# Gate, mix and two later layer norms of a windowed-attention block regrouped into fused VectorE operations

### Which function is being tuned?

```python
local = _local_attention(heads(q), heads(k), heads(v))
...
remote = lat_out @ rout_w + rout_b
remote_h = remote.reshape(B, S, N_HEADS, HEAD_DIM).transpose(0, 2, 1, 3)
gate = jax.nn.sigmoid(local @ gl_w + remote_h @ gr_w)
mixed = gate * local + (1.0 - gate) * remote_h
...
x = x + ga * attn_out
h = _layernorm(x, axis=-1) * (1 + cb) + sb
x = x + gb * _L0_ffn_ref(h, ...)   # its last step: (y - mu) * rsqrt(var + 1e-05) * ln_g + ln_b
```

### What was edited?

The remote projection now has 17 columns a head (16 channels and the gate's column, with its sign turned), laid out as the local output is. One VectorE product gives the local output and its gate column; one GpSimd subtraction gives the difference and, in column 16 of each head, the gate's argument. ScalarE takes tanh of half of it, and VectorE forms `(tanh + 1) * dif` and `0.5 * that + remote`. In both later norms VectorE does `(x - mean) * scale` and `* rstd + shift` as two scalar-tensor-tensor operations, and GpSimd's scale, shift and final sum are gone.

```diff
-        rem = sb("rem", [P, RING, D + H])
+        rem = sb("rem", [P, RING, H, HD + 1])
...
# GpSimd
             def difference(t):
                 pool.wait_ge(local_ready, done(t))
                 pool.wait_ge(rem_ready, done(t))
-                pool.wait_ge(dg_ready, done(back(t, 1)))
-                pool.tensor_tensor(heads(dif[:, :]), local[:, :, :], heads(rem[:, t[1] % RING, 0:D]), ALU.subtract)\
-                    .then_inc(dif_ready, 1)
+                pool.wait_ge(tg_ready, done(back(t, 1)))
+                pool.wait_ge(th_ready, done(back(t, 1)))
+                pool.tensor_tensor(dif[:, :, :], local[:, :, :], rem[:, t[1] % RING, :, :], ALU.subtract).then_inc(dif_ready, 1)
-            def scale2(t):     # h2a = h2n * c1
-            def shift2(t):     # h2 = h2a + s1
-            def scale3(t):     # ya = h3 * g3
-            def finish(t):     # y = ya + ux
...
# ScalarE
-            def gate_exp(t):
-                act.wait_ge(z_ready, done(t))
-                act.wait_ge(g1_ready, done(back(t, 1)))
-                act.activation(ez[:, :], z[:, :], ACT.Exp, scale=-1.0).then_inc(ez_ready, 1)
+            def gate_tanh(t):
+                act.wait_ge(dif_ready, done(t))
+                act.wait_ge(tg_ready, done(back(t, 1)))
+                act.activation(th[:, :], dif[:, :, HD], ACT.Tanh, scale=0.5).then_inc(th_ready, 1)
...
# VectorE
-            def gate_local(t):
-                dve.tensor_tensor(zl[:, :], heads(p_misc[:, :], 32)[:, :, HD], srec[:, :], ALU.mult).then_inc(zl_ready, 1)
             def local_out(t):
                 dve.wait_ge(srec_ready, done(t))
                 dve.wait_ge(dif_ready, done(back(t, 1)))
-                dve.tensor_tensor(local[:, :, :], heads(p_misc[:, :], 32)[:, :, 0:HD], bc(srec[:, :], HD), ALU.mult)\
+                dve.tensor_tensor(local[:, :, :], heads(p_misc[:, :], 32)[:, :, 0:HD + 1], bc(srec[:, :], HD + 1), ALU.mult)\
                    .then_inc(local_ready, 1)
-            def gate_sum(t):   # z = zl + rem[gate columns]
-            def gate_one(t):   # g1 = ez + 1
-            def gate_recip(t): # gate = 1 / g1
             def gate_dif(t):
-                dve.wait_ge(gate_ready, done(t))
+                dve.wait_ge(th_ready, done(t))
                 dve.wait_ge(dif_ready, done(t))
-                dve.tensor_tensor(heads(dg[:, :]), heads(dif[:, :]), bc(gate[:, :], HD), ALU.mult).then_inc(dg_ready, 1)
+                dve.wait_ge(mixT_psum, done(back(t, 1)))
+                dve.scalar_tensor_tensor(out=heads(mix[:, :]), in0=bc(th[:, :], HD), scalar=1.0, in1=dif[:, :, 0:HD],
+                                         op0=ALU.add, op1=ALU.mult).then_inc(tg_ready, 1)
             def mix_heads(t):
-                dve.tensor_tensor(mix[:, :], dg[:, :], rem[:, t[1] % RING, 0:D], ALU.add).then_inc(mix_ready, 1)
+                dve.wait_ge(tg_ready, done(t))
+                dve.scalar_tensor_tensor(out=heads(mix[:, :]), in0=heads(mix[:, :]), scalar=0.5,
+                                         in1=rem[:, t[1] % RING, :, 0:HD], op0=ALU.mult, op1=ALU.add).then_inc(mix_ready, 1)
-            def norm2(t):      # h2n = (x1 - mean) * rstd2
-            def norm3(t):      # h3 = (h2 - mean) * rstd3
+            def scale2(t):
+                wait_apart(dve, (mv2_ready, done(t)), (h2_ready, done(back(t, 1))))
+                dve.scalar_tensor_tensor(out=h2a[:, :], in0=x1[:, t[1] % 2, :], scalar=mv2[:, 0:1], in1=per_batch(c1, t),
+                                         op0=ALU.subtract, op1=ALU.mult).then_inc(h2a_ready, 1)
+            def shift2(t):
+                wait_apart(dve, (rstd2_ready, done(t)), (h2a_ready, done(t)), (h3_ready, done(back(t, 1))))
+                dve.scalar_tensor_tensor(out=h2[:, :], in0=h2a[:, :], scalar=rstd2[:, :], in1=per_batch(s1, t),
+                                         op0=ALU.mult, op1=ALU.add).then_inc(h2_ready, 1)
+            def scale3(t):     # h3 = (h2 - mean) * g3, waits mv3 and y of the tile before
+            def finish(t):     # y = h3 * rstd3 + ux, waits rstd3, h3, ux and the store of y two tiles back
```

More of the change, by code:

```diff
@@ L103, in build @@
         brk = sb("brk", [P, 1])
-        wro = sb("wro", [P, D + H])
+        wro = sb("wro", [P, H, HD + 1])
         wo = sb("wo", [P, (B + 1) * KC * D])
@@ L147, in build @@
         loT = sb("loT", [P, P])
-        rem = sb("rem", [P, RING, D + H])
+        rem = sb("rem", [P, RING, H, HD + 1])
         ssum = sb("ssum", [P, H])
         srec = sb("srec", [P, H])
[L151 to L158, removed]
+        local = sb("local", [P, H, HD + 1])
+        dif = sb("dif", [P, H, HD + 1])
+        th = sb("th", [P, H])
         mix = sb("mix", [P, D])
@@ L165, in build @@
         rstd2 = sb("rstd2", [P, 1])
-        h2n = sb("h2n", [P, D])
         h2a = sb("h2a", [P, D])
@@ L173, in build @@
         ux = sb("ux", [P, D])
-        ya = sb("ya", [P, D])
         y = sb("y", [P, 2, D])
@@ L179, in build @@
         wv_in = y[:, :, :].rearrange("p a d -> p (a d)")
-        wo_in = rem[:, 0:2, :].rearrange("p r d -> p (r d)")[:, 0:KC * D]
+        wo_in = rem[:, 0:2, :, :].rearrange("p r h k -> p (r h k)")[:, 0:KC * D]
         p_a, p_qkv, p_misc = bank("p_a"), bank("p_qkv"), bank("p_misc")
@@ L233, in build @@
         o_psum = counted("o_psum", "PE", 2)
[L234 to L238, removed]
+        ssum_ready, srec_ready, local_ready = (counted(n, "DVE", 2) for n in ("ssum_ready", "srec_ready", "local_ready"))
+        th_ready = counted("th_ready", "ACT", 2)
+        tg_ready, mix_ready = (counted(n, "DVE", 2) for n in ("tg_ready", "mix_ready"))
         dif_ready = counted("dif_ready", "POOL", 2)
@@ L242, in build @@
         out_psum, x1_ready = counted("out_psum", "PE", 2), counted("x1_ready", "DVE", 2)
-        st2_ready, mv2_ready, ve2_ready, h2n_ready = (
-            counted(n, "DVE", 3) for n in ("st2_ready", "mv2_ready", "ve2_ready", "h2n_ready"))
+        st2_ready, mv2_ready, ve2_ready, h2a_ready, h2_ready = (
+            counted(n, "DVE", 3) for n in ("st2_ready", "mv2_ready", "ve2_ready", "h2a_ready", "h2_ready"))
         rstd2_ready, rstd3_ready = counted("rstd2_ready", "POOL", 3), counted("rstd3_ready", "POOL", 3)
[L246 to L249, removed]
+        ux_ready = counted("ux_ready", "POOL", 3)
+        st3_ready, mv3_ready, ve3_ready, h3_ready, y_ready = (
+            counted(n, "DVE", 3) for n in ("st3_ready", "mv3_ready", "ve3_ready", "h3_ready", "y_ready"))
         def done(t):
@@ L375, in _ @@
                 pool.memset(t[:], 0.0).then_inc(su_pool, 1)
-            pool.memset(rem[:, 2:4, :].rearrange("p r d -> p (r d)"), 0.0).then_inc(su_pool, 1)
+            pool.memset(rem[:, 2:4, :, :].rearrange("p r h k -> p (r h k)"), 0.0).then_inc(su_pool, 1)
             for t in (obg, c1, s1, g3, b3):
@@ L449, in add_u @@
                 pool.tensor_tensor(ux[:, :], x1[:, t[1] % 2, :], per_batch(b3, t), ALU.add).then_inc(ux_ready, 1)
-            def scale2(t):
-                wait_apart(pool, (h2n_ready, done(t)))
-                pool.tensor_tensor(h2a[:, :], h2n[:, :], per_batch(c1, t), ALU.mult).then_inc(h2a_ready, 1)
-            def shift2(t):
-                wait_apart(pool, (h2a_ready, done(t)), (h3_ready, done(back(t, 1))))
-                pool.tensor_tensor(h2[:, :], h2a[:, :], per_batch(s1, t), ALU.add).then_inc(h2_ready, 1)
-            def scale3(t):
-                wait_apart(pool, (h3_ready, done(t)))
-                pool.tensor_tensor(ya[:, :], h3[:, :], per_batch(g3, t), ALU.mult).then_inc(ya_ready, 1)
-            def finish(t):
[L468 to L471, removed]
             def slot(t, stages):
@@ L487, in slot @@
                     part3(k)
-                if D:
-                    scale2(d)
                 if C:
                     difference(c)
-                if D:
-                    shift2(d)
                 if T:
@@ L500, in slot @@
                     mask(m, 3)
-                if D:
-                    scale3(d)
-                    finish(d)
                 if A:
@@ L536, in _ @@
             act.dma_start(wrv[:, :, :], rkv_w[:, LD:2 * LD].rearrange("(k p) n -> p k n", p=P)).then_inc(loaded_w, 16)
-            act.dma_start(wro[0:LD, 0:D], rout_w).then_inc(loaded_w, 16)
-            act.dma_start(wro[LD:LD + 1, 0:D], rout_b).then_inc(loaded_w, 16)
+            act.dma_start(wro[0:LD, :, 0:HD], rout_w.rearrange("p (h k) -> p h k", k=HD)).then_inc(loaded_w, 16)
+            act.dma_start(wro[LD:LD + 1, :, 0:HD], rout_b.rearrange("p (h k) -> p h k", k=HD)).then_inc(loaded_w, 16)
             act.dma_start(brq[:, :], rq_b).then_inc(loaded_w, 16)
@@ L622, in remote @@
                 act.wait_ge(dif_ready, done(back(t, RING)))
-                act.activation(rem[:, t[1] % RING, :], p_qkv[:, 0:D + H], ACT.Copy).then_inc(rem_ready, 1)
-            def gate_exp(t):
-                act.wait_ge(z_ready, done(t))
-                act.wait_ge(g1_ready, done(back(t, 1)))
```

(72 more changed lines are left out.)

### What did one profiled run look like?

One profiled execution on the slowest core, in us unless ns is written; L12 is line 12 of the kernel. 1 busy time (PEld: TensorE's weight loads), 2 busy tenths in 40 slices (PEclk: granted clock), 3 DMA queues, 4 the chain that ended last, 5 costly groups with the idle time before them and its releaser, 6 DMA issues. The chain is left out here.

```text
span 629.9 us, 21526 instructions
## 1 busy us (share of the span) xinstructions
PE 549.4 (87%) x6447; PEld 422.1 (67%) x6447; DVE 570.6 (91%) x2318; ACT 483.0 (77%) x1062; POOL 496.4 (79%) x756
## 2 busy tenths in 40 slices
PE   2659999999979999999979999999979999999851
PEld 2257677777757677777767677777767777777630
DVE  5759999999979999999979999999979999999943
ACT  1658788888869788888878888888867888888830
POOL 3357788888868788888868788888868789888885
PEclk9969999999989999999999999999989999999975
DMA  8373000000000000000000000000000000000000
GB/s 279 117 275 130 3 2 3 10 11 10 11 15 10 11 4 9 10 11 10 11 16 10 10 10 11 11 10 3 11 15 10 10 11 10 11 10 11 10 10 17
DMA packets 12772, 18.33 MB, mean 29 GB/s; under 512 B 1925, under 2 KB 10718, under 8 KB 12510
## 3 DMA queue, kind: packets, MB, share of 16 engines
q1 hardware_dynamic: 10764, 15.43, 7.0%
q10 hardware_dynamic: 1874, 1.31, 0.8%
HBM read 12.52 MB, written 4.22 MB: 27 GB/s over the span
## 5 line engine op out<-in xcount | busy, mean ns | idle before, releaser
L1199 DVE CUSTOM_DVE_ANT_0 junk<-p_x,cst 128x256 bf16<-128x256 f32 x448 | 164.7, 413 | 0.9
L590 ACT ACTIVATE pr<-p_y 128x512 f32<-128x512 f32 x232 | 132.2, 600 | 18.7 <-PE p_y L823 17.8
L417 POOL TENSOR_TENSOR rstd<-ve,half 128x1 f32<-128x1 f32 x104 | 56.8, 555 | 47.1 <-DVE ve L1119 47.1
L407 POOL TENSOR_SCALAR_AFFINE_SELECT pr<-pr 128x512 f32<-128x512 f32 x132 | 86.7, 659 | 7.8 <-ACT pr L590 6.8
L802 PE MATMUL p_x<-kst,qst 96*128 96x128 bf16 x512 | 83.1, 220 | 0.0
L823 PE MATMUL p_y<-qst,kst 112*128 112x128 bf16 x528 | 81.2, 218 | 0.2
L411 POOL TENSOR_SCALAR_AFFINE_SELECT pr<-pr 128x512 f32<-128x512 f32 x116 | 80.8, 697 | 0.0
L822 PE MATMUL p_y<-qst,kst 112*128 112x128 bf16 x464 | 73.9, 220 | 5.0 <-DVE qst L1219 4.2
L801 PE MATMUL p_x<-kst,qst 96*128 96x128 bf16 x448 | 75.1, 221 | 1.5 <-DVE mx L1199 0.7
L581 ACT ACTIVATE qst<-p_x 96x1024 bf16<-96x1024 bf16 x66 | 67.3, 1020 | 4.4 <-PE p_x L780 2.4
L837 PE MATMUL p_pv<-pr,vp 128*18 128x128 f32 x1984 | 68.3, 278 | 1.6 <-POOL pr L411 1.6
(11 more groups left out here) (163 smaller groups left out, 1643.4 us busy)
## 6 DMA issues: line engine op xcount, KB each, us to landing
out_y<-y SPq DMA_DIRECT2D x32, 128.0 KB, 1.7
x_all<-in_x SPq DMA_DIRECT2D x1, 3072.0 KB, 17.7
pr<-in_wmod SPq DMA_DIRECT2D x1, 1024.0 KB, 10.3
cst<-in_consts SPq DMA_DIRECT2D x1, 1024.0 KB, 5.0
row<-in_rows SPq DMA_DIRECT2D x1, 816.0 KB, 7.4
x_all<-in_x SPq DMA_DIRECT2D x1, 768.0 KB, 6.7
wqk<-in_qkv_w ACTq DMA_DIRECT2D x1, 512.0 KB, 3.8
pr<-in_wmod SPq DMA_DIRECT2D x1, 512.0 KB, 5.3
```

What stands on the lines that cost most here:

```text
L407: ins = pool.affine_select(out=own, in_=own, compare_op=ALU.is_ge, fill=0.0, base=-1, pattern=[[0, 4], [1, P]], channel_multiplier=-1)
L590: act.activation(pr[:, 2 * i:2 * i + 2, :, :], src, ACT.Exp).then_inc(exp_done[i], 1)
L1199: ins = dve.tensor_tensor_reduce(scr, p_x[i % 2][:, at:at + 2 * P], smask, 1.0, -3.0e38, ALU.add, ALU.max, mx[:, h:h + 1])
```

### How long did it take before?

| | before |
|---|---|
| time, median of 3 runs | 631.23 us (631.13 to 631.7) |
| the profiled execution's own span | 629.9 us |
| VectorE (DVE) busy | 570.6 us, 91%, 2318 instructions |
| TensorE (PE) busy | 549.4 us, 87% |
| GpSimd (POOL) busy | 496.4 us, 79%, 756 instructions |
| ScalarE (ACT) busy | 483.0 us, 77%, 1062 instructions |

### Did it help?

Faster: a run takes 1.6% less time than it did.

| | before | after |
|---|---|---|
| time, median of 4 runs | 631.18 us | 622.80 us |
| range of the runs | 629.79 to 631.70 | 622.48 to 623.96 |
| ratio, 95% interval | | 0.9844 (0.9807 to 0.9882) |
| the profiled execution's own span | 629.9 us | 621.2 us |
| VectorE busy, instructions | 570.6 us, 2318 | 546.5 us, 2252 |

The kernel is faster: by 8.4 us (1.3%) going by the two medians, by 1.6% going by the ratio of the runs, whose interval takes in both. The span is 8.7 us shorter, VectorE is busy 24.1 us less and GpSimd 81.3 us less: most of what was shed does not show.

A forecast was written before the change was run, and what follows sets the result against it. VectorE was taken to bound the steady slot; 0.4 us a slot from its operations plus about 0.05 from fewer GpSimd collisions, over some 34 slots, made 15 us: 631.2 - 15 = 616 us, range 604 to 629.

The forecast's parts named there:

- four small operations of VectorE: Gate sum (0.528 us), plus-one (0.640), gate's reciprocal (0.242) and gate column's own product (0.167) leave each slot: 1.58 us.
- VectorE bounds the slot: Steady loop: VectorE, busy 17.23 of 17.50 us, sets the pace; removing its work shortens the slot until TensorE binds.
- The stretch of 17.50 us: Steady part of the loop, taken as one slot: VectorE busy 17.23 us, TensorE 16.78, ScalarE and GpSimd 15.11 each.
- VectorE gains 0.2 to 0.8 us a slot, taken as 0.4: VectorE per slot: 1.58 us of gate operations removed, two operations from GpSimd add 0.8 to 1.4 us.
- the sum: Whole kernel: 0.45 us a slot over some 34 slots makes 15 us, so 631.2 - 15 = 616 us.
- some 34 equal slots: Whole loop: a gain of 0.45 us in each of some 34 slots makes 15 us, most of which should show.
- GpSimd's relief: GpSimd sheds four operations, leaving fewer collisions and removing short VectorE waits: about 0.05 us more a slot.
- the two extra VectorE operations: Second shift and final sum, moved from GpSimd to VectorE, add between 0.8 and 1.4 us a slot.
- a longer wait for the gate: ScalarE before the tanh: 0.74 us idle lengthens by perhaps half a microsecond, two more operations standing ahead in the chain.
- ScalarE's slack: ScalarE's 2.4 us of slack in a slot takes up part of the longer wait for the gate.
- The path to slower: Six two-operand VectorE operations collide with GpSimd, held exponentials starve TensorE: 0.25 us a slot lost, about 640 us; slower 0.11.
- TensorE's room of 0.7 us: Steady slot: TensorE, busy 16.78 of 17.50 us, binds only after 0.7 us; the 0.45 us gain lies inside.

### Why was the prediction right in direction and range, and its size half met?

The main cause of the measured 8.4 us: VectorE, which bounds the steady slot of the kernel before (busy 16.67 of 16.87 us), is busy 0.79 us less (15.88), and the slot falls to 16.56. The gate's part of the change brings it: four small operations of VectorE are gone, and the gated difference is shorter. With the gate and mix changed alone and the norms as before the kernel had a ratio of 0.9852 (0.9804 to 0.9900) to before, the whole change 0.9844 (0.9807 to 0.9882), and VectorE was busy 15.85 and 15.88 us a slot. More than half of the shed work (0.48 of 0.79 us) is given back as waits: 0.28 before the residual, by the order in which the gate's steps stand, and 0.20 by two operations that depend on each other and stand side by side.

- **That VectorE bounds the slot, and the way is faster: right.** 616 us with a range of 604 to 629 was forecast, 622.8 measured. The stretch of 17.50 us on which this rested was not one slot; the slots before were 16.87 or 17.56 us long. The two readings taken from it, VectorE idle for 0.27 us and 0.7 us of room for TensorE, are 0.20 and 0.72 in the slot of 16.87.
- **VectorE gains 0.2 to 0.8 us a slot, taken as 0.4: right for the operations counted, too small for the whole, and the time of a slot right by luck.** From one start to the next, in the slots of 16.87 and 16.56 us, the four small operations had taken 1.41 us, and the four operations of the two norms take 0.97 us more than two did: 0.44 in all. But VectorE shed 0.79, as operations that the sum had left at their old size became shorter too: over the whole span the gated difference went from 772 to 475 ns and the first norm's operation, which the change does not touch, from 738 to 517. Within a pass, six slots (the second to the seventh) took 102.7 us before on average and 99.9 after, 0.47 us each, next to the 0.45 of the forecast. That they agree is luck: more was shed, and waits gave part of it back. The average also mixes 0.31 us in the slots of 16.87 us and 1.00 in those of 17.56.
- **That the gain can be counted over some 34 equal slots: wrong, and this is where the sum fails in its arithmetic.** The sum had 15 us. The four passes gained 11.3 us inside (24 slots), where 0.45 each makes 10.8; the rest, for which the sum had over 4, lost 2.6: the drain after the last full slot gained 3.8 us; from the start to the second residual 1.1 was lost, and 5.3 in all where one pass follows another. That makes the span's 8.7 us. The slot across the second of the three changes of pass took 21.8 us against 18.7; over all eight kernels that were profiled, the two slots around such a change took between 34.8 and 38.8 us, so part of that loss is scatter of a single profile, and which part is left open.
- **That GpSimd's relief is worth 0.05 us: wrong.** With four idle GpSimd operations put back where the old ones stood, the same VectorE instructions were busy 17.09 instead of 15.88 us a slot, and the kernel took 1.0147 (1.0091 to 1.0203) of before. So the two extra VectorE operations did not raise VectorE's busy time over that of the gate changed alone (15.88 against 15.85 us): with GpSimd relieved, others became shorter. It is no fixed credit: with the norms changed alone and the old gate kept, VectorE was busy 17.44 us a slot, and the kernel 2.5% slower (1.0207 to 1.0304). Which operations are held up changes with their place beside GpSimd: there the gate sum took 165 ns (528 before), but the gated difference 822 (772 before, 475 in the whole change) and the wide copy 985 (875 before). The two halves do not add, and no run shows more closely why.
- **That a longer wait for the gate comes to half a microsecond, part of which ScalarE's slack takes up, with nothing for it in the sum: wrong, and the largest part of what the slot gives back.** The wait before the tanh is 1.70 us where the old exponential waited 0.74, so it grew by 0.96. The local product now comes after two norm operations, the second of which waits for the first, and the sixth pair's exponentials queue behind the tanh. TensorE's output projection comes late, and VectorE waits 0.28 us a slot for it before the residual, 13.5 us in all against 4.0. With the tanh moved behind that pair of exponentials, VectorE's order untouched, the slot fell from 16.56 to 16.12 us and the kernel to 0.9662 (0.9610 to 0.9713). With the local product ahead of the two norm operations it was 16.34 us and 0.9641 (0.9603 to 0.9678).
- **A wait that the prediction did not name.** The second shift stands directly behind the product that it reads: 0.68 us from one start to the next, where an operation of that size with no such tie behind it takes 0.40. The first of the pair, whose waits are written in the same form, has no idle time before it, so the form alone is not it. With the local product put between the two, both waits went: the slot is 16.04 us and the kernel 0.9536 (0.9483 to 0.9589), 4.6% faster than before where the change as made is 1.6%.
- **The path to slower (all operations collide, exponentials starve TensorE, 640 us): its two mechanisms are real.** With GpSimd's load put back the collisions made a kernel slower than before, and the exponentials held behind the tanh did delay TensorE. In the change as made the relief of GpSimd kept the collisions small.
- **TensorE's room of 0.7 us: enough for the gain of the change.** The fastest steady slot seen, with the local product between the second norm's two operations, was 16.04 us, with TensorE busy 15.98.

### What carries over to other kernels?

Fusing on the busiest engine pays as far as its new order does not make it wait: after moving work, look at what now stands ahead of the value that another engine waits for, and what queues in that engine behind the wait. Put an independent operation between two that depend on each other. Here moving one operation, which did both, was worth twice the whole change (ratio 0.9844 to 0.9536). Cost a VectorE operation by what GpSimd does beside it, not by its size alone. And count a gain per slot only over the slots that are alike.

### What did the runs show of the hardware?

VectorE and GpSimd hold each other up. In the kernel before, the gate sum reads 16 elements a partition. First a slot at the start of a sequence (timeline of VectorE, and GpSimd beside it), then a steady slot (VectorE, then GpSimd beside it):

```profile
329.83 0.16 DVE L1272 TENSOR_TENSOR z<-zl,rem 128x16 f32<-128x16 f32 x1
329.80 0.78 POOL L454 TENSOR_TENSOR h2a<-h2n,c 128x256 f32<-128x256 f32 x1 [0.58 <-DVE h2n L1305]
```

```profile
310.78 0.65 DVE L1272 TENSOR_TENSOR z<-zl,rem 128x16 f32<-128x16 f32 x1
```

```profile
310.68 0.73 POOL L454 TENSOR_TENSOR h2a<-h2n,c 128x256 f32<-128x256 f32 x1 [1.67 <-DVE h2n L1305]
311.36 0.73 POOL L434 TENSOR_TENSOR dif<-local,rem 128x256 f32<-128x256 f32 x1
```

The same addition takes 0.16 us where it starts nearly together with the GpSimd operation, whose record begins 0.03 us earlier and is 0.05 us longer than in the steady slot. It takes 0.65 us beside a GpSimd operation that started 0.10 us earlier, and ends 0.02 us behind that one. With the norms changed alone no GpSimd operation had started ahead of it, and it took 158 to 168 ns in all of its 34 executions. Before, its median over 34 was 0.654 us and its shortest 0.160, so of the 1.58 us that the four small gate operations took, some 0.85 us was such waiting (an estimate: the means of the sum and the plus-one, 0.528 and 0.640 us, less the 0.160 that as many elements take when they are not held up). The Trainium skill, "SBUF — State Buffer", section "SBUF: two separate sides", says that VectorE and GpSimd share one pair of ports, taken whole by whichever starts first for its entire instruction when the VectorE operation runs in a two-port mode, or has two SBUF inputs and the GpSimd operation reads SBUF. This trace agrees: the sum has two SBUF inputs and ends with GpSimd's operation, which reads SBUF, while the local product, which reads one input from PSUM, took 428 to 439 ns in all of its 34 executions after the change.

Most of the difference between the two lengths of slot before comes from this too. In the slot of 16.87 us VectorE's wide copy starts 0.02 us ahead of a GpSimd addition, and the addition takes 1.27 us; in that of 17.56 the addition starts 0.11 us ahead, and the copy takes 1.17:

```profile
269.70 0.69 DVE L1219 COPY qst<-mrow 16x2048 bf16<-16x2048 bf16 x1
269.72 1.27 POOL L449 TENSOR_TENSOR ux<-x,b 128x256 f32<-128x256 f32 x1
303.47 0.73 POOL L449 TENSOR_TENSOR ux<-x,b 128x256 f32<-128x256 f32 x1
303.58 1.17 DVE L1219 COPY qst<-mrow 16x2048 bf16<-16x2048 bf16 x1
```

Beside this addition, a copy that started 0.09 to 0.12 us ahead of it took at most 0.71 us, and one that started 0.11 to 0.13 us behind it 1.16 to 1.18. With a lead of only 0.01 to 0.03 us the copy took 0.69 us in five slots and 1.31 in three others, so starts that close do not tell from the records who is held up. After the change the copy took 0.97 us at most, and 0.76 in the median.

Scalar-tensor-tensor operations with two SBUF inputs are held up as well: in the mean the second shift took 487 ns in the whole change and 672 with the local product moved ahead of it, its place beside GpSimd being another.

The tanh between exponentials took 0.23 us, and no other work on ScalarE shows beside it. The Trainium skill, "ScalarE: Activation LUTs", section "Table sets: the hidden batching unit", lists exp and tanh in one table set, so that no load stands between them; by that rule the 34 switches are free, and the trace agrees: in a steady slot the tanh starts at 291.78 us and the next exponentials at 291.92, 0.14 us later; behind the old gate's exponential it was 0.12.
